# Gated cross-attention and quantised feed-forward on one core: the feed-forward moved from one batch behind the attention to two

## The chip, the core and the metric

The program runs on one core of a Trainium2 chip. The core has five engines that run at the same time, each with its own list of instructions that it takes strictly in order: TensorE (PE, matrix products; its weight loads are listed as PEld), VectorE (DVE), ScalarE (ACT), GpSimd (POOL) and SyncE (SP, which here only issues DMA transfers). They wait for one another through semaphores. PE writes into PSUM, eight banks of 2 KB per partition; everything else lies in SBUF. The metric is the device time of one launch in microseconds (us).

## What is computed

Eight batches of 256 rows and 512 columns pass through a gated cross-attention and then a gated feed-forward whose activations are rounded to 8 bits and whose weights are signs times a mean:

```python
x = x + tanh(g_xattn[0]) * mha(layernorm(x), ctx, ctx)      # 16 heads of 32, causal
x = x + tanh(g_ffn[0])   * ffn(layernorm(x))

def bit_linear(x, w, b, dim):
    n = x / sqrt(mean(x * x) + 1e-6) * dim ** -0.5
    s = 127 / max(max|n|, 1e-5)                               # one scale per row
    return (clip(round(n * s), -128, 127) / s) @ (sign(w) * mean|w|).T + b

ffn = bit_linear(gelu(bit_linear(x, w1, b1, 512)), w2, b2, 2048)   # 512 -> 2048 -> 512
```

The softmax is exact in the sense that each row's largest score is subtracted before the exponential.

## The kernel before

All five engine programs are written by hand, one Python function per piece of work, and a `step` function per engine sets the order. A batch has two blocks of 128 rows (`t`), 16 heads taken in 8 pairs (`p`) and 4 groups of 128 columns (`g`).

**Attention of one batch.** q and k are kept as stacks of a rounded part and a remainder, made on ACT (`q_high` L703, `k_high`) and DVE (`q_low`, `k_low`) and turned by DMA transposes that SP issues. PE makes the 16 heads' scores (L868 to L873) into four slots of PSUM, DVE reads each slot and takes the row maxima (`row_max` L1173), `split_max` packs them, PE turns them (`turn_max` L879), and DVE copies them into the stack (`spread_max` L1191, L1194), so that a second product (`shifted` L894, L895) gives scores with the maximum already subtracted. ACT takes the exponential (`exp` L754), POOL zeroes what is above the diagonal (`mask_probs` L599), PE multiplies by v (`times_v` L908), ACT copies that to SBUF (`keep_oT` L765), PE turns it back (`turn_back` L922), DVE divides by the row sums (`scale_att` L1201, L1205), and POOL or DVE adds it to x (`x_mid`, L610, L1214). k's scale comes from `k_largest` on DVE (L1133), a PE product that spreads it over the partitions (`spread_k` L846), and `k_largest_all` (L1139). The scores of heads 0 to 13 of the next batch are made during the attention of this one and at its end; heads 14 and 15 later.

**Feed-forward of one batch.** DVE takes the statistics of x_mid (`y_group`, `y_stats`, `y_centre`), a limit per row and rounds to y_int (L1232 to L1268); POOL gives the gain and the scale cut in three bf16 parts (`gain_of_y` L558, `split_dq` L562 to L571). PE turns y_int and those parts (`turn_y` L935, L939), ACT copies them out (L731, L778). Then PE makes eight products `up` (L954, L958), alternately into two banks `ps_f`, and ACT takes the gelu of each (L738). ACT sums squares (L744), DVE takes the largest |h| of each half row block (`largest_h` L1274), POOL works out the scale (`rms_gain`, `rms_limit`, L525 to L546), DVE and POOL round h (`round_h` L1280, L552), SP issues four transposes of h, PE multiplies by w2 (`down` L971, L974), ACT scales the sum out of PSUM (`keep_down` L771) and POOL adds x_mid (`finish` L579).

**The order.** Step n does the feed-forward products of batch n-1 beside the end of batch n's scores, then the attention of batch n, and ends with `down` of batch n-1 and with the whole y chain of batch n, which step n+1 needs at once. Step 0 is attention alone, step 8 feed-forward alone. On every engine steps 1 to 4 are a loop of two rounds with two steps each (`pipeline` L112); inside it a wait counts in a register (`hold` L82). Steps 0 and 5 to 8 are written out. On SP the loop covers other steps. Weights are loaded and their signs and sums taken by ACT and DVE during steps 0 and 1.

Of the kernel before, what the change touches and what calls it, by code (L numbers as in the profile page):

```python
# [32 lines left out]
BF16 = mybir.dt.bfloat16  # L33
# [5 lines left out]
P = 128  # L39
# [11 lines left out]
PARTS = 3  # L51
STACKED = 16 * NT
HALF = H // 2
EARLY = 14
LONE = EARLY - 2

# [11 lines left out]
DVE_LINKS = 42  # L68
POOL_LINKS = 17
ROUND16 = 1536.0  # L70


class Batch:


    def __init__(self, n, half, parity):
        self.n, self.half, self.par = n, half, parity

        self.second = not isinstance(n, int) or n + 2 < B


def hold(eng, passed, sem, value):  # L82


    eng.wait_ge(sem, value)
    if not isinstance(value, int):
        eng.sem_inc(passed, 1)


class Chain:  # L90
# [3 lines left out]
    def __init__(self, eng, passed, sem, per_round):  # L94
        self.eng, self.passed, self.sem, self.per_round = eng, passed, sem, per_round
        self.base, self.count = 0, 0

    def mark(self, ins):

        self.count += 1  # L100
        ins.then_inc(self.sem, 1)
        return self.base + self.count

    def wait(self):

        self.eng.wait_ge(self.sem, self.base + self.count)

    def hold(self, value=None):

        hold(self.eng, self.passed, self.sem, self.base + self.count if value is None else value)  # L110

    def link(self, ins):  # L112

        self.mark(ins)
        self.hold()


def pipeline(eng, step, chain=None, first=1, last=B - 2):


    for n in range(first):
        step(Batch(n, n // 2, n % 2), attn=True, ffn=n > 0, prep=True)
    rounds = (last + 1 - first) // 2
    before = chain.count if chain else 0
    with eng.Fori(0, rounds) as i:
        if chain:
            chain.base, chain.count = chain.per_round * i + before, 0
        step(Batch(2 * i + first, i + first // 2, 1), attn=True, ffn=True, prep=True)
        step(Batch(2 * i + first + 1, i + first // 2 + 1, 0), attn=True, ffn=True, prep=True)
        if chain:  # L130
            assert chain.count == chain.per_round, chain.count
    if chain:
        chain.base, chain.count = before + rounds * chain.per_round, 0
    for n in range(last + 1, B - 1):
        step(Batch(n, n // 2, n % 2), attn=True, ffn=True, prep=True)
# [1332 lines left out]
```

## Time and profile before

| what | value |
|---|---|
| three timed runs | 452.25 us median (445.1, 452.25, 453.74) |
| the profiled execution | 446.62 us, its span 444.5 us |
| mean granted TensorE clock in the span | 0.919 of full speed |
| busy: PE, DVE, ACT, POOL | 315.3, 291.2, 248.1, 225.8 us |
| DMA | 46.76 MB, 105 GB/s mean over the span |

The profile shows one execution. Busy times of the engines overlap; no engine is busy for more than 71% of the span, so a share of busy time alone does not tell what bounds it. PE's share counts a matmul longer while the clock that the throttle grants is low. In the order fences below, a row is an instruction in program order on one engine: line, operation, output tile, input tiles, shape, and xN where N equal ones follow one another; line numbers of the kernel before and of the changed kernel differ.

### The profile page before, as it was taken

What the parts mean: (1) busy time and instruction counts of PE and PEld (TensorE: products, weight loads), DVE (VectorE), ACT (ScalarE), POOL (GpSimd) and SP (SyncE); (2) the same over time, 40 slices, a digit from 0 to 9 for tenths busy, and PEclk for the clock granted to TensorE, in tenths of its full rate; (3) what the DMA queues carried; (4) which work ended last, traced back from release to release, by engine and by line L of the source; (5) the groups of instructions that cost most, each with busy time, mean ns of one, the idle gap of its engine ahead of it and who ended that gap; (6) DMA issues with size and microseconds to landing.
All of it is one profiled execution on the core that took longest, in us unless ns stands there. A gap on an engine that the chain in (4) does not pass through costs nothing.

```text
span 444.5 us, 6846 instructions
## 1 busy us (share of the span) xinstructions
PE 315.3 (71%) x1994; PEld 165.6 (37%) x1994; DVE 291.2 (66%) x704; ACT 248.1 (56%) x362; POOL 225.8 (51%) x397
## 2 busy tenths in 40 slices
PE   0045485835887779786987598769877797798657
PEld 0013253311553245433543255325532463344222
DVE  2757855748488956897389748985888357614532
ACT  1862586326844667185735864487446653864460
POOL 8200222324484448455566448556755475567551
PEclk9999578886999889988898989999998899989999
DMA  4999870254256540927065514562564321022123
GB/s 184 398 198 331 172 116 1 46 145 95 49 70 146 128 87 14 193 82 138 0 125 158 109 32 88 147 142 49 73 164 86 58 43 39 15 49 47 49 47 94
DMA packets 112617, 46.76 MB, mean 105 GB/s; under 512 B 103760, under 2 KB 103760, under 8 KB 112080
## 3 DMA queue, kind: packets, MB, share of 16 engines
q1 hardware_dynamic: 109904, 38.07, 40.5%
q10 hardware_dynamic: 2688, 8.39, 5.1%
q8 instruction: 12, 0.20, 0.2%
q14 instruction: 13, 0.11, 0.1%
HBM read 17.05 MB, written 4.19 MB: 48 GB/s over the span
## 4 chain that ended last, share of the span: by engine, by line
PE 25%; POOL 15%; DVE 15%; ACT 14%; issue 13%; SPq 10%; DMA 6%; POOLq 1%; ACTq 0%; DVEq 0%
SPq L369 9%; PE ps_f L954 5%; PE ps_f L974 5%; PE ps_q L908 5%; DMA x_in<-in_x 4%; POOL pT L599 4%; ACT junk L744 3%; POOL h_int L552 3%; ACT pT L754 3%; PE ps_s L894 2%; ACT q_src L703 2%; DVE neg_max L1173 2%; ACT h L738 2%; DVE xn L1118 2%; DVE mag_part L1294 1%
## 5 line engine op out<-in xcount | busy, mean ns | idle before, releaser
L954 PE MATMUL ps_f<-w_sign,yT 128*128 128x512 f16 x256 | 73.2, 413 | 26.4 <-ACT h L738 26.4
L1173 DVE TENSOR_REDUCE neg_max<-ps_s 128x3 f32<-128x384 f32 x128 | 65.8, 552 | 36.6 <-PE ps_s L873 36.3
L754 ACT ACTIVATE pT<-ps_s,exp_scale 128x768 f32<-128x768 f32 x64 | 57.6, 901 | 54.1 <-PE ps_s L895 50.5
L599 POOL TENSOR_SCALAR_AFFINE_SELECT pT<-pT 128x256 f32<-128x256 f32 x128 | 51.8, 429 | 63.8 <-ACT pT L754 61.4
L908 PE MATMUL ps_q<-pT,v_aug 128*64 128x256 f32 (+1 forms) x512 | 61.8, 367 | 4.6 <-POOL pT L599 4.1
L974 PE MATMUL ps_f<-w_sign,hT 128*128 128x512 f16 x256 | 61.1, 389 | 3.0 <-DMA hT<-h_int 3.0
L738 ACT ACTIVATE h<-ps_f,dq_y 128x512 f32<-128x512 f32 x64 | 42.3, 681 | 20.4 <-PE ps_f L958 20.1
L868 PE MATMUL ps_s<-k_stack,q_stack 96*128 96x128 f16 x128 | 30.2, 236 | 27.5 <-DMA k_stack<-k_src 18.8
L894 PE MATMUL ps_s<-q_stack,k_stack 128*128 128x256 f16 x128 | 31.5, 299 | 25.3 <-ACT pT L754 24.4
L954 PEld LDWEIGHTS ps_f<-w_sign,yT 128*128 128x128 f16 x256 | 24.2, 104 | 61.4 <-ACT h L738 34.7
L908 PEld LDWEIGHTS ps_q<-pT,v_aug 128*64 128x64 f32 x512 | 33.6, 148 | 29.3 <-issue 13.4
L1274 DVE TENSOR_REDUCE amax_h<-h 128x1 f32<-128x1024 f32 x32 | 38.2, 1211 | 7.4 <-ACT h L738 7.4
L873 PE MATMUL ps_s<-mask,ident_b 128*128 128x256 bf16 x128 | 38.6, 302 | 0.0
L870 PE MATMUL ps_s<-k_stack,q_stack 96*128 96x256 f16 x128 | 38.3, 299 | 0.0
L974 PEld LDWEIGHTS ps_f<-w_sign,hT 128*128 128x128 f16 x256 | 25.4, 101 | 31.9 <-DMA hT<-h_int 3.4
L765 ACT ACTIVATE oT<-ps_q 128x256 f32<-128x256 f32 x64 | 24.3, 381 | 18.6 <-PE ps_q L908 18.6
L744 ACT ACTIVATE junk<-h 128x1024 bf16<-128x1024 f32 x32 | 33.6, 1051 | 0.3
L1201 DVE RECIPROCAL inv_sum<-ps_f 128x8 f32<-128x8 f32 x32 | 6.5, 203 | 38.3 <-PE ps_f L922 38.3
L525 POOL TENSOR_SCALAR w_h<-ssq 128x1 f32<-128x1 f32 x16 | 4.9, 308 | 49.1 <-ACT junk L744 49.0
L552 POOL TENSOR_SCALAR h_int<-h,qs_h 128x1024 f16<-128x1024 f32 x23 | 27.3, 1189 | 2.0
L922 PE MATMUL ps_f<-ident_f,oT 128*128 128x128 f32 x128 | 25.1, 287 | 4.0 <-ACT oT L765 2.7
L868 PEld LDWEIGHTS ps_s<-k_stack,q_stack 96*128 96x128 f16 x128 | 13.2, 103 | 39.1 <-DMA k_stack<-k_src 19.5
(136 smaller groups left out, 620.7 us busy)
## 6 DMA issues: line engine op xcount, KB each, us to landing
x_in<-in_x SPq DMA_DIRECT2D x8, 512.0 KB, 4.3
v_in<-in_ctx SPq DMA_DIRECT2D x8, 512.0 KB, 4.0
out_y<-y_out SPq DMA_DIRECT2D x16, 256.0 KB, 2.5
h<-in_w1T ACTq DMA_DIRECT2D x2, 1024.0 KB, 11.7
h<-in_w2T ACTq DMA_DIRECT2D x2, 1024.0 KB, 7.9
h_int<-in_w1T ACTq DMA_DIRECT2D x1, 1024.0 KB, 14.1
hT<-in_w1T ACTq DMA_DIRECT2D x1, 1024.0 KB, 16.1
h_int<-in_w2T ACTq DMA_DIRECT2D x1, 1024.0 KB, 12.4
```

Source lines behind the costliest of these rows:

```text
L369: sp.dma_start_transpose(stacked[:, heads, t * P:(t + 1) * P], src[:, t, heads, :].rearrange("p h e -> p (h e)")).then_inc(done[half], 16)
L552: pool.tensor_scalar(h_int[t][:, cols], h[t][:, cols], qs_h[:, t:t + 1], ROUND16, ALU.mult, ALU.add).then_inc(h_int_ready, 1)
L599: last = pool.affine_select(out=diag, in_=diag, pattern=[[0, 2], [1, P]], compare_op=ALU.is_ge, fill=0.0, base=0, channel_multiplier=-1)
L738: act.activation(h[t][:, part * 512:(part + 1) * 512], ps_f[k % 2][:, :], ACT.Gelu, scale=dq_y[:, t:t + 1]).then_inc(gelu_done, 1)
L744: act.activation(junk[:, cols], h[t][:, cols], ACT.Square, accum_out=ssq[:, t, half:half + 1]).then_inc(ssq_done, 1)
L754: act.activation(pT[p % 4][:], ps_s[0][:, :, 0:CAUSAL], ACT.Exp, scale=exp_scale[b.par][:]).then_inc(exp_done, 1)
L868: pe.matmul(s[:, 0:P], q[:, 0:P], k[:, 0:P], start=True, stop=False, skip_group_check=True)
L894: pe.matmul(s[:, 0:S], k[:, 0:P], q[:, 0:S], start=True, stop=True)
L908: last = pe.matmul(ps_q[p % 2][2 * HD * j:2 * HD * (j + 1), 0, queries], v_aug[:, k, 2 * p + j, :], pT[p % 4][:, j, keys], start=k == 0, s ...
L954: pe.matmul(ps_f[k % 2][:, :], yT[:, c, t, :], w1_sign[:, c, cols], start=c == 0, stop=False)
L974: last = pe.matmul(bank, hT[t][:, i, :], w2_sign[:, i, :], start=False, stop=i == NI - 1)
L1173: dve.tensor_reduce(neg_max[:, :, ORDER[i]], score_bank(i)[:, 0:CAUSAL].rearrange("p (s k) -> p s k", k=P), AX.X, ALU.max, negate=True).th ...
```

## The change

The feed-forward of batch f = n-2, and not n-1, stands in step n; y of batch n-1 is finished in step n. There are ten steps: 0 and 1 are attention alone, 2 to 7 attention of batch n with the feed-forward of batch n-2, 8 and 9 feed-forward of batches 6 and 7 alone. `down` of a batch's second row block moves behind the start of the next step, `down` of batches 6 and 7 goes into the banks of the scores. Preparation of q and k runs two batches ahead, all eight transposes of a batch are issued at a step's start, and x_in and x_mid have three buffers, dq_y and dq_h two. Loops, `Batch`, `hold` and `pipeline` are gone: every wait is on a constant. turn_y, the spread of k's maximum and dq's parts use the banks `ps_q` and no longer `ps_f`.

```diff
-class Batch:
...
-def pipeline(eng, step, chain=None, first=1, last=B - 2):
...
-        x_in = [sb(f"x_in{i}", [P, NT, D]) for i in range(2)]
+        x_in = [sb(f"x_in{i}", [P, NT, D]) for i in range(3)]
...
+        k_all_ps = ps_q[0][:, 1, 0:P]
...
+        steps = range(B + 2)
+        last_attn = B - 1
+        alone = B - 2
...
         @engines.sync
...
+            for n in steps:
+                f = n - 2
+                if n + 2 < B:
+                    load_x(n + 2)
+                    load_v(n + 2)
+                if n + 1 < B:
+                    turn_qk(n + 1)
...
+                if f >= 0:
+                    for t in range(NT):
+                        move_h(f, t)
...
         @engines.gpsimd
...
+            for n in steps:
+                f, y = n - 2, n - 1
+                attn, ffn = n < B, n >= 2
+                if attn:
+                    copy_v(n)
+                if 1 <= f <= alone:
+                    finish(f - 1, 1)
+                if ffn:
+                    add_b2(f)
+                if 0 <= y < B:
+                    gain_of_y(y)
+                if ffn:
+                    rms_gain(f, 0)
+                    rms_limit(f, 0)
+                    round_h(f, 0)
+                    rms_back(f, 0)
+                if 1 <= y < B:
+                    split_dq(y)
...
+                if attn:
+                    mask_probs(n, 0)
...
         @engines.scalar
...
+            for n in steps:
...
+                    keep_oT(n, 2)
+                    if after < B:
+                        q_high(after)
+                    exp(n, 5)
...
+                    keep_oT(n, 4)
+                    if after < B:
+                        k_high(after)
+                    exp(n, 7)
+                    if ffn:
+                        keep_down(f, 0)
...
         @engines.tensor
...
+            for n in steps:
...
+                if 1 <= f <= alone:
+                    down(f - 1, 1, 0)
+                    down(f - 1, 1, 1)
...
+                if attn:
+                    turn_max(n)
+                if ffn:
+                    up(f, 6)
+                if n + 2 < B:
+                    spread_k(n + 2)
+                if ffn:
+                    up(f, 7)
```

Three places of the order follow, each in a step in the middle of the run.

POOL, before, a written-out step from the first statistics of h to the masks of the first pairs (L599):

```order
L525 TENSOR_SCALAR w_h<-ssq 128x1
L527 TENSOR_TENSOR gain_h<-w_h,minus_half 128x1
L533 TENSOR_SCALAR lim_h<-amax_h,gain_h 128x1
L536 TENSOR_SCALAR lim_h<-amax_h,gain_h,lim_h 128x1
L538 TENSOR_TENSOR inv_h<-lim_h,minus_one 128x1
L539 TENSOR_SCALAR qs_h<-inv_h,gain_h 128x1
L546 TENSOR_SCALAR dq_h<-lim_h,w_scale 128x1
L552 TENSOR_SCALAR h_int<-h,qs_h 128x1024
L599 AFFINE_SELECT pT<-pT 128x2x128 x6
```

The same place in the changed kernel (masks are L523, the rounding of h L478, the parts of dq L492 to L501):

```order
L483 TENSOR_TENSOR gain_y<-w_y,minus_half 128x2
L450 TENSOR_SCALAR w_h<-ssq 128x1
L452 TENSOR_TENSOR gain_h<-w_h,minus_half 128x1
L458 TENSOR_SCALAR lim_h<-amax_h,gain_h 128x1
L461 TENSOR_SCALAR lim_h<-amax_h,gain_h,lim_h 128x1
L463 TENSOR_TENSOR inv_h<-lim_h,minus_one 128x1
L464 TENSOR_SCALAR qs_h<-inv_h,gain_h 128x1
L478 TENSOR_SCALAR h_int<-h,qs_h 128x1024
L470 TENSOR_SCALAR dq_h<-lim_h,w_scale 128x1
L492 TENSOR_SCALAR inv_dq<-inv_y,inv_w 128x2
...
L501 TENSOR_TENSOR dq_parts<-rest_dq,dq_parts 128x6
L523 AFFINE_SELECT pT<-pT 128x2x128 x4
```

The gain of y and the five instructions of dq's parts, which stood at the end of a step before, now stand ahead of the first mask, on both sides of h's chain.

DVE, before, from the packing of the maxima to the largest |h| of the second row block (L1274 is `largest_h`, L1133 `k_largest`):

```order
L1180 TENSOR_TENSOR neg_max<-neg_max 128x16
L1184 CAST max_hl<-neg_max 128x2x16
L1186 TENSOR_TENSOR max_hl<-neg_max,max_hl 128x2x16
L1274 TENSOR_REDUCE amax_h<-h 128x1
L1191 COPY maxT<-ps_s 32x256
L1194 COPY q_stack<-maxT 32x1024
L1194 COPY q_stack<-maxT 32x3072
L1280 TENSOR_SCALAR h_int<-h,qs_h 128x1024
L1133 TENSOR_REDUCE k_amax<-v_in 128x1
L1274 TENSOR_REDUCE amax_h<-h 128x1 x2
```

In the changed kernel, from the stack's copies on (L1227 is `largest_h`, L1079 `k_largest`, L1235 the rounding of h; between the packing and these stands a `y_group`):

```order
L1139 COPY q_stack<-maxT 32x3072
L1079 TENSOR_REDUCE k_amax<-v_in 128x1
L1227 TENSOR_REDUCE amax_h<-h 128x1
L1176 BN_AGGR mv_y<-bn_y 128x2 x2
...
L1188 TENSOR_SCALAR xc<-x_mid,mv_y 128x512 x2
...
L1227 TENSOR_REDUCE amax_h<-h 128x1
L1085 TENSOR_REDUCE k_top<-ps_q 128x1
L1202 TENSOR_SCALAR lim_y<-amax_y,gain_y 128x1 x2
...
L1221 TENSOR_SCALAR y_int<-xc,qs_y 128x512 x2
L1210 TENSOR_SCALAR dq_y<-lim_y,w_scale 128x2
L1235 TENSOR_SCALAR h_int<-h,qs_h 128x1024
```

k's maximum now stands ahead of both maxima of h's first row block, and the y chain of the other batch between them and the rounding of h.

PE, before, the end of the gelu phase and the first pair (L879 turns the maxima, L908 is `times_v`, L846 spreads k's maximum):

```order
L879 MATMUL ps_s<-ident_h,max_hl 32x128 x2
L954 MATMUL ps_f<-w_sign,yT 128x512 x4
L958 MATMUL ps_f<-b_parts,dq_partsT 128x512
...
L908 MATMUL ps_q<-pT,v_aug 64x256 x2
L908 MATMUL ps_q<-pT,v_aug 64x128 x2
L846 MATMUL ps_f<-ident_f,k_amax 128x128
```

The same place in the changed kernel (L812 turns the maxima, L894 and L896 are `up`, L781 spreads k's maximum, L826 is `shifted`):

```order
L812 MATMUL ps_s<-ident_h,max_hl 32x128 x2
L894 MATMUL ps_f<-w_sign,yT 128x512 x4
L896 MATMUL ps_f<-b_parts,dq_partsT 128x512
L781 MATMUL ps_q<-ident_f,k_amax 128x128
L894 MATMUL ps_f<-w_sign,yT 128x512 x4
L896 MATMUL ps_f<-b_parts,dq_partsT 128x512
L826 MATMUL ps_s<-q_stack,k_stack 128x256
```

The spread of k's maximum stood behind the first `times_v`; it now stands ahead of the last `up`.

## Rows read from the trace of the kernel before

**Rows 1.** ScalarE's timeline, L778, five of eight: start us, us, engine line op.

```profile
86.76 0.36 ACT L778 ACTIVATE dq_partsT<-ps_f 9x256 bf16<-9x256 bf16 x1
...
285.07 0.36 ACT L778 ACTIVATE dq_partsT<-ps_f 9x256 bf16<-9x256 bf16 x1
...
329.27 0.36 ACT L778 ACTIVATE dq_partsT<-ps_f 9x256 bf16<-9x256 bf16 x1
...
376.34 0.36 ACT L778 ACTIVATE dq_partsT<-ps_f 9x256 bf16<-9x256 bf16 x1
...
418.02 0.36 ACT L778 ACTIVATE dq_partsT<-ps_f 9x256 bf16<-9x256 bf16 x1
```

**Rows 2.** Timelines of PE, DVE, POOL and ACT after batch 5's attention.

```profile
320.83 3.62 PE L974 MATMUL ps_f<-w_sign,hT 128*128 128x512 f16 x16
...
323.23 0.47 DVE L1223 BATCH_NORM_STATS2 bn_y<-x_mid 128x6 f32<-128x128 f32 x2
...
324.26 0.37 DVE L1232 BATCH_NORM_AGGREGATE mv_y<-bn_y 128x2 f32<-128x24 f32 x2
...
326.87 0.88 DVE L1268 TENSOR_SCALAR y_int<-xc,qs_y 128x512 f16<-128x512 f32 x2
...
328.20 0.21 POOL L571 TENSOR_TENSOR dq_parts<-rest_dq,dq_parts 128x6 bf16<-128x6 f32 x1
...
328.77 0.60 ACT L731 ACTIVATE yT<-ps_f 128x512 f16<-128x512 f16 x1 [0.33 <-PE ps_f L939]
```

**Rows 3.** ScalarE's timeline in steps 5 and 7: next batch's q, first exponentials.

```profile
290.67 2.00 ACT L703 ACTIVATE q_src<-xn 128x1024 f16<-128x1024 f32 x2 [0.18 <-DVE xn L1118]
...
299.43 0.90 ACT L754 ACTIVATE pT<-ps_s,exp_scale 128x768 f32<-128x768 f32 x1
...
388.55 0.90 ACT L754 ACTIVATE pT<-ps_s,exp_scale 128x768 f32<-128x768 f32 x1
```

**Rows 4.** Windows in steps 5, 6: us, busy PE, PEld, DVE, ACT, POOL, PEclk, DMA.

```profile
284.00:329.00 45.00, 35.69 (x251) 19.57 (x252) 35.08 (x87) 28.27 (x44) 28.77 (x49) 1.00 0.52 104
348.80:350.40 1.60, 1.60 (x10) 0.87 (x10) 0.69 (x2) 0.00 (x0) 0.77 (x2) 0.55 0.04 10
```

**Rows 5.** VectorE's timeline in step 5: maxima, packing, the stack's copies, k's maximum.

```profile
290.56 1.01 DVE L1173 TENSOR_REDUCE neg_max<-ps_s 128x3 f32<-128x384 f32 x2
...
293.88 0.16 DVE L1180 TENSOR_TENSOR neg_max<-neg_max 128x16 f32<-128x16 f32 x1
...
295.96 1.30 DVE L1194 COPY q_stack<-maxT 32x1024 f16<-32x1024 f16 x2
...
299.18 1.21 DVE L1133 TENSOR_REDUCE k_amax<-v_in 128x1 f32<-128x1024 f32 x1
```

**Rows 6.** POOL and PE in step 5: h's limit, first mask, first values.

```profile
296.08 1.33 POOL L536 TENSOR_SCALAR lim_h<-amax_h,gain_h,lim_h 128x1 f32<-128x1 f32 x1
...
300.66 0.78 POOL L599 TENSOR_SCALAR_AFFINE_SELECT pT<-pT 128x256 f32<-128x256 f32 x2
...
301.49 0.87 PE L908 MATMUL ps_q<-pT,v_aug 128*64 128x256 f32 x8
...
308.62 0.36 POOL L536 TENSOR_SCALAR lim_h<-amax_h,gain_h,lim_h 128x1 f32<-128x1 f32 x1
```

**Rows 7.** PE's timeline in step 6: shifted scores after an idle stretch, first values.

```profile
347.01 0.39 PE L894 MATMUL ps_s<-q_stack,k_stack 128*128 128x256 f16 x1 [2.66 <-ACT pT L754]
...
348.83 1.55 PE L908 MATMUL ps_q<-pT,v_aug 128*64 128x256 f32 x8
```

**Rows 8.** Start of the program: ACT, DVE, ACT.

```profile
43.19 0.90 ACT L754 ACTIVATE pT<-ps_s,exp_scale 128x768 f32<-128x768 f32 x1 [8.12 <-PE ps_s L895]
...
48.68 2.28 DVE L1294 TENSOR_REDUCE mag_part<-hT 128x1 f32<-128x2048 f32 x1
...
100.89 2.00 ACT L703 ACTIVATE q_src<-xn 128x1024 f16<-128x1024 f32 x2 [8.71 <-DVE xn L1118]
```

**Rows 9.** End of the program: ACT's last square.

```profile
428.92 1.06 ACT L744 ACTIVATE junk<-h 128x1024 bf16<-128x1024 f32 x1
```

More of the change, by code:

```diff
@@ L54 @@
 EARLY = 14
+AHEAD = 10
 LONE = EARLY - 2
@@ L101, in mark, with wait @@
         ins.then_inc(self.sem, 1)
[L102 to L110, printed above, removed]
+        return self.count
+    def wait(self, value=None):
+        self.eng.wait_ge(self.sem, self.count if value is None else value)
     def link(self, ins):
         self.mark(ins)
-        self.hold()
-def pipeline(eng, step, chain=None, first=1, last=B - 2):
[L121 to L135, printed above, removed]
-    step(Batch(B - 1, (B - 1) // 2, 1), attn=True, ffn=True, prep=False)
-    step(Batch(B, B // 2, 0), attn=False, ffn=True, prep=False)
+        self.wait()
 def build(nc, x, ctxT, ctx, g_xattn, g_ffn, w1T, b1, w2T, b2, out):
@@ L471, in _ @@
+            for f in (alone, last_attn):
+                for t in range(NT):
+                    store(f, t)
             for t in range(NT):
@@ L833, in step @@
-                if ffn and attn:
-                    keep_down(1)
-            pipeline(act, step, last=B - 4)
+                        gelu(f, k)
+                    square(f, 0, 0)
+                    gelu(f, 3)
+                    square(f, 0, 1)
+                    gelu(f, 4)
+                    gelu(f, 5)
+                    if not attn:
+                        square(f, 1, 0)
+                    gelu(f, 6)
+                    gelu(f, 7)
+                    if not attn:
+                        square(f, 1, 1)
@@ new lines, in _ @@
+            row_max(0, 8, 9)
+            for n in steps:
+                f, y, after = n - 2, n - 1, n + 2
+                attn, ffn, prep, prep2 = n < B, n >= 2, n + 1 < B, n + 2 < B
+                if attn:
+                    row_max(n, 10, 11, 12, 13, 14, 15)
+                    split_max(n)
+                if prep:
+                    scale_exp(n + 1)
+                if 0 <= y < B:
+                    sums = y_group(y, 3)
+                if attn:
+                    spread_max(n)
+                if n == 0:
+                    q_low(1)
+                    k_low(1)
+                    sum_weights(3)
+                if prep2:
+                    k_largest(after)
@@ L1437, in step @@
[L1437 to L1440 removed]
+                    if f == last_attn:
+                        finish(alone, 1)
+                        finish(f, 0)
+                        finish(f, 1)
+                    continue
+                if prep2:
+                    stats1(after)
+                if ffn:
+                    largest_h(f, 1, 1)
+                if n and prep:
+                    row_max(n + 1, 0, 1)
```

1079 lines of the change are left out of this document (490 added, 589 removed).

## The prediction, made before the changed kernel ran

> **What bounds the kernel now.** I read ScalarE's timeline first, for one mark per step: the copy of dq's parts, which opens the gelus of a step. The reader sees it at 285.07, 329.27, 376.34 and 418.02, so the written-out steps 5, 6 and 7 last 44.2, 47.1 and 41.7 us; the four steps of the loop take 285.07 - 86.76 = 198.3 [rows 1]. 8.71 of those are one idle stretch of ScalarE in step 1, which waits for the normalised x [rows 8]; without it a loop step takes 47.4. Second, the timelines of four engines behind one attention. `down` ends at 320.83 + 3.62 = 324.45, and the mark of the next step comes at 329.27: 4.8 us in which the y chain runs alone, DVE's statistics at 324.26 to y_int's end at 327.75, POOL's parts until 328.41, then PE and ScalarE [rows 1, 2]. Third, the gelu phase: mark to first exponential is 299.43 - 285.07 = 14.4 in step 5, with a q_src of 2.00 inside, and 388.55 - 376.34 = 12.2 in step 7, where no next q is made [rows 1, 3]. Fourth, the attention: the first values follow the exponential by 2.1 (301.49), and `down` starts 19.3 later [rows 2, 3, 6]. Last the windows: in 45 us of step 5 PE is busy 35.7 and DVE 35.1 [rows 4]. No engine is full; each step is a chain of 2.2 to 4.8 (seam), 12 to 14 (gelus), 2, 19 and 4 us, and DVE has 10 us to give in it.
>
> **The change, part by part.** I count a step from the end of `down` of the second row block, b.
>
> Seam: y is finished earlier, so behind b there remain, on ScalarE, keep_down, two copies yT at 0.60 and the mark [rows 2]. Estimate: mark at b + 2.2. The lower end is 0.9 (parts to mark now, 328.41 to 329.27), the upper 4.8 (nothing gained) [rows 1, 2]. Gain 2.6 a step.
>
> q_high leaves the gelus: 12.2 in place of 14.4, so the first exponential could come at b + 14.4. It goes between exponentials 4 and 5, and k_high between 6 and 7. ScalarE is busy 28.3 of 45 [rows 4], so this costs the attention between 0 and 2.0; I take 0.8, since the exponentials there already wait for other engines most of the time.
>
> spread_k moves ahead of the last `up`, so PE now waits there for DVE's k_largest, and behind it wait the last gelu and the shifted scores. DVE's queue laid end to end: scores 14 and 15 stand behind the third `up`, ready at about b + 6.3 (now their maxima start 5.5 after the mark, behind the 3 us of the normalising [rows 1, 5]; I take 4.1 after it). Maxima 1.0 to 7.3; packing 0.5; y_group 1.03 (323.23 to 324.26); the turn on PE, now covered by a reduce of h, is waited for, 1.2 by estimate; then the stack's copies 1.6 to 11.7; k's maximum 1.21 to 12.9 [rows 2, 5]. The product spreads at 13, and the last `up` needs some 2 us more than without that wait: exponential at b + 16.4. If h comes late the wait costs nothing (0); if DVE is 1 us later throughout, 3. Taken: 2.
>
> POOL's queue before the first mask. DVE goes on: first half of h to 14.0, y's statistics and centring (half of the 3.5 of [rows 2]) to 15.7, second half of h to 16.9. From the second limit to the first mask POOL now takes 300.66 - 296.08 = 4.6 with its rounding of h [rows 6]; the changed order adds dq's five instructions, 326.87 to 328.41 = 1.5 [rows 2]. 16.9 + 4.6 + 1.5, and 0.8 to the values (300.66 to 301.49), gives 23.8; where the second limit takes 0.36, as at 308.62, and not 1.33 [rows 6], 22.9. I take 22.9. Without that queue the values would start at 16.4 + 2.1 = 18.5: a hole of 4.4 on PE. Bounds: 0 (POOL early) and 5.3. The first rounding, masks 1 and 2 and norm1(n+2) queue behind it, but PE waits for the same POOL and loses nothing further.
>
> The Trainium skill, page "SBUF — State Buffer", section "Who interferes with whom", says that VectorE copies and tensor_scalars in their two-port modes and GpSimd shut each other out for a whole instruction. The 1.33 at 296.08, which ends with the stack's copies begun at 295.96, agrees, and the 0.36 at 308.62 shows the same instruction free. In the changed order the rounding of y and h on DVE stands beside POOL's chain; by that rule the sum would be about 1 us a step higher, 6 us in all.
>
> Loop registers: written-out steps 5 and 6 mean 45.6 against 47.4 in the loop; this 1.8 is already in the numbers above, since all my rows are from written-out steps. One rounding of half a row block leaves POOL for good and DVE does only its old half: nothing, POOL has 16 us free [rows 4]. SP's eight transposes at the step's start, three buffers, other PSUM banks: nothing, covered by the 14 us before PE wants the next heads; without that cover the first heads of the next batch come late and PE fills with values instead.
>
> A full step: 22.9 + 19.3 + 0.9 (scores 10 and 11, bias product) + 3.6 (`down`) + 0.8 = 47.5; with the bounds 46.3 to 49.5. That is no shorter than a loop step: the seam, q_high and the registers win some 6, the spread and the masks give as much back.
>
> Start: the first exponential is at 43.19 now. DVE's q_low, k_low and one weight sum (until 48.68 + 2.28 = 51.0 [rows 8]) and k's third maximum will stand ahead of PE's first shifted scores: about 50. Attention 0 with its weight work took 86.76 - 43.19 - 4.8 = 38.8 [rows 1, 2, 8]; a second attention from exponential to b takes 324.45 - 299.43 = 25.0 [rows 2, 3]; with 2.2 for the mark, the first gelus start at 50 + 38.8 + 25.0 + 2.2 = 116. Bounds: 109 (exponential at 43.2 after all) and 127 (one more idle stretch like the 8.71, and two weight sums in the way).
>
> End: step 6 makes no next q and k: 47.5 - 2 (spread) - 2 (ScalarE's pieces) = 43.5. Step 7 until its attention ends: 41.7 - 3.6 - 4.8 + 3 (mask hole without the spread) = 36.3. Tail: `down` 3.6, mark 2.2, gelus of batch 6 alone 428.92 - 418.02 = 10.9, 2.2 for the next mark, and from there the 444.5 - 418.02 = 26.5 that the last feed-forward takes now, plus 2 for the downs of batch 6 between its products [rows 1, 9]: 47.4.
>
> Sum: 116 + 4 x 47.5 + 43.5 + 36.3 + 47.4 = 433.2 of span, and 446.62 - 444.5 = 2.1 around it: 435.3, against 446.62 of the profiled execution. The median of the runs is 452.25, 5.6 above that execution, so a median may stand a little above the sum: **437 us**.
>
> **The rivals.** *A, the masks don't wait.* If DVE reaches the second half of h by b + 13 (the turn of the maxima is ready in time, gelus come earlier), POOL is through when the exponential comes; then the values start near 18.5. For it: DVE's 10 free us [rows 4]. Against: everything on DVE stands in one queue between scores 15 and POOL's limit. Time: 437 - 4 x 4.4 - 2 x 3 = 413. Chance 0.18.
>
> *B, slower: the hole lowers TensorE's clock.* In step 6 PE stood idle 2.66 before 347.01; the values behind that took 1.55, at a granted clock of 0.55 in that stretch, near the lower of its two levels (1.2 and 2.4 GHz), where 0.87 was taken in step 5 at full clock [rows 4, 6, 7]. A hole of 4.4 before the values comes in each of six steps. If all eight pairs of a step then run at 1.55, that is 8 x 0.68 = 5.4 a step: 437 + 6 x 5.4 = 469. It ends above 452.25 from 2.5 us a step. Against: in step 6 the clock was back after one pair, and the hole comes with scores in front of it. The Trainium skill, "TensorE: Matmul & The Clock Gate", section "HAM oscillation — how this bites in real kernels", says that waits between dense stretches of products throttle the clock anew in every round; the trace agrees for one pair, not for a whole attention. Chance 0.14.
>
> *C, no change: the start is longer.* Two attentions share weights, maxima and loads on DVE and ScalarE; the first gelus at 127 and not at 116: 448. For it: the 8.71 of idle time and the exponentials that wait for weight sums at the start [rows 8]. Chance 0.20.
>
> **How the numbers follow.** The forecast holds 0.48; its own range, from the bounds of the steps, is 430 to 447. The range must leave out no more than 2 in 10: it takes in most of A and all of C, from 411 to 456, and leaves out B and the lower edge of A. 2% of the median is 9 us, about what runs that spread from 445.1 to 453.74 can tell: faster is below 443.2, slower above 461.3. Faster: A 0.18 and five sixths of the forecast, 0.40: 0.58. Slower: most of B, 0.11. The rest, C and the edges, is 0.31.
>
> **What would show it.** In the changed profile: the mark 2 to 2.5 behind the end of `down`; the first gelu mark near 116; four steps near 47.5 from mark to mark; PE's longest wait of a step named after POOL's mask, 4 us before the first values, with POOL in dq's parts just before; a second wait of about 2 before the spread of k's maximum, named after DVE's k_amax; values at 0.87 behind the hole (B: 1.55). Wrong would be: masks that start with the exponential (A), a first mark beyond 122 (C), a `down` that waits for transposes, or a wait for x or v at a step's start, for which I have set nothing.

## The result: slower by 3.2%

| | median us | runs | 
|---|---|---|
| before | 448.38 | 10 (445.1 to 453.74) |
| changed | 462.08 | 10 (457.75 to 464.0) |

The ratio is 1.032, 95% interval 1.026 to 1.037. The forecast was 437, the range 411 to 456; 462 lies above it. The profiled execution of the changed kernel took 463.97 us, with a span of 462.3 and a mean granted clock of 0.893 (before: 444.5 and 0.919).

The marks first: ScalarE's copy of dq's parts, six of eight, which answer to [rows 1].

```profile
119.27 0.36 ACT L714 ACTIVATE dq_partsT<-ps_q 9x256 bf16<-9x256 bf16 x1
...
221.86 0.36 ACT L714 ACTIVATE dq_partsT<-ps_q 9x256 bf16<-9x256 bf16 x1
...
271.98 0.36 ACT L714 ACTIVATE dq_partsT<-ps_q 9x256 bf16<-9x256 bf16 x1
...
324.30 0.36 ACT L714 ACTIVATE dq_partsT<-ps_q 9x256 bf16<-9x256 bf16 x1
...
372.16 0.36 ACT L714 ACTIVATE dq_partsT<-ps_q 9x256 bf16<-9x256 bf16 x1
...
416.49 0.36 ACT L714 ACTIVATE dq_partsT<-ps_q 9x256 bf16<-9x256 bf16 x1
```

From 271.98 to 324.30 a step lasts 52.3, from 221.86 to 271.98 it lasts 50.1; the two steps before these repeat the pattern with 52.4 and 50.2. 47.5 was forecast, and none of the four is shorter than 50. Batch 6's step takes 47.9, batch 7's 44.3, and the tail 462.3 - 416.5 = 45.8.

What one step is made of, on PE in the step from 221.86: the spread of k's maximum, the second shifted pair, two equal products of the next scores, the first two pairs' values, the third, and the bias product that opens the last `down` (columns as in [rows 6]; in brackets the idle time ahead and what ended it).

```profile
232.69 0.32 PE L781 MATMUL ps_q<-ident_f,k_amax 128*128 128x128 f32 x1 [1.54 <-DVE k_amax L1079]
...
237.08 0.28 PE L826 MATMUL ps_s<-q_stack,k_stack 128*128 128x256 f16 x1 [2.67 <-ACT pT L676]
...
237.42 0.22 PE L801 MATMUL ps_s<-k_stack,q_stack 96*128 96x128 f16 x1
...
237.74 0.31 PE L801 MATMUL ps_s<-k_stack,q_stack 96*128 96x128 f16 x1
...
242.81 1.55 PE L840 MATMUL ps_q<-pT,v_aug 128*64 128x256 f32 x8 [4.33 <-POOL pT L523]
...
245.04 1.55 PE L840 MATMUL ps_q<-pT,v_aug 128*64 128x256 f32 x8
...
250.32 0.87 PE L840 MATMUL ps_q<-pT,v_aug 128*64 128x256 f32 x8
...
266.36 0.38 PE L914 MATMUL ps_f<-w_part,offset 128*128 128x512 f16 x1
```

The wait of 1.54 for DVE's k_amax and the hole of 4.33 behind POOL's mask are there. The two pairs behind the hole take 1.55 each, the third 0.87 [rows 6, 7]. From 242.81 to the bias product at 266.36 the attention takes 23.6, and to the first product behind it, at 266.58, 23.8; the forecast has 21.0 for the second stretch (19.3, 0.9 for two scores and the bias product, 0.8 for ScalarE's pieces).

The granted clock along the same stretch (length, then busy PE, PEld, DVE, ACT, POOL, then the clock as a share of full speed, DMA):

```profile
238.20:244.00 5.80, 1.47 (x10) 0.77 (x8) 5.67 (x12) 0.32 (x1) 5.16 (x13) 0.50 0.49 93
244.00:246.00 2.00, 2.00 (x14) 0.97 (x12) 1.66 (x7) 0.85 (x2) 0.15 (x1) 0.50 0.00 0
246.00:249.40 3.40, 3.40 (x19) 1.67 (x16) 0.00 (x0) 3.40 (x8) 1.58 (x4) 0.72 0.00 0
249.40:261.00 11.60, 10.09 (x90) 6.57 (x88) 7.50 (x17) 8.44 (x13) 8.26 (x18) 1.00 0.00 0
261.00:265.30 4.30, 3.79 (x22) 1.90 (x20) 4.16 (x11) 1.52 (x4) 0.97 (x3) 0.60 0.65 122
265.30:270.00 4.70, 4.66 (x27) 2.65 (x28) 3.41 (x9) 0.00 (x0) 3.20 (x3) 1.00 0.25 88
```

The clock stands at half, which is 1.2 GHz, from 238 on, through the hole and the first two pairs, is 0.72 on the mean while they end, and falls a second time near the end of the attention. The product at 237.74 is already slower (0.31) than the equal one at 237.42 (0.22), so the first fall comes ahead of the hole of 4.33, behind idle times of 1.54 and 2.67 us with 1.7 us of products between them; the hole prolongs it. The wait of 2.67 for the exponential alone does not decide it: step 5 of the kernel before has the same wait, and the product behind it runs at full clock (0.28; behind 2.66 in step 6 it takes 0.39 [rows 7]).

```profile
300.39 0.28 PE L894 MATMUL ps_s<-q_stack,k_stack 128*128 128x256 f16 x1 [2.66 <-ACT pT L754]
```

Ahead of the second fall PE waited 1.51 for DVE's row maxima.

What ended the hole, on DVE, ScalarE and POOL: the second maximum of h; the first exponential; the rounding of h, the last of dq's parts, the first two masks.

```profile
235.32 1.21 DVE L1227 TENSOR_REDUCE amax_h<-h 128x1 f32<-128x1024 f32 x1
```

```profile
236.13 0.90 ACT L676 ACTIVATE pT<-ps_s,exp_scale 128x768 f32<-128x768 f32 x1
```

```profile
238.63 1.62 POOL L478 TENSOR_SCALAR h_int<-h,qs_h 128x1024 f16<-128x1024 f32 x1 [0.20 <-POOL qs_h L464]
...
241.82 0.21 POOL L501 TENSOR_TENSOR dq_parts<-rest_dq,dq_parts 128x6 bf16<-128x6 f32 x1
241.98 1.49 POOL L523 TENSOR_SCALAR_AFFINE_SELECT pT<-pT 128x256 f32<-128x256 f32 x4
```

The rounding starts 2.1 behind h's maximum, and its end at 240.25 is followed by 1.7 us of dq's scale and parts before the masks may start. The exponential had been there since 236.13 + 0.90 = 237.03.

The end of the attention in the step before, DVE and PE: remainders of q, a rounding of h, remainders of k, the row sums of group 2, and PE's last turns.

```profile
205.32 2.05 DVE L1071 TENSOR_TENSOR q_src<-xn,q_src 128x512 f16<-128x512 f32 x2
...
208.79 0.74 DVE L1235 TENSOR_SCALAR h_int<-h,qs_h 128x1024 f16<-128x1024 f32 x1
...
211.43 1.40 DVE L1109 SCALAR_TENSOR_TENSOR k_src<-v_in,k_scale,k_src 128x512 f16<-128x512 f32 x2
212.75 0.20 DVE L1146 RECIPROCAL inv_sum<-ps_f 128x8 f32<-128x8 f32 x1
```

```profile
213.55 0.92 PE L854 MATMUL ps_f<-ident_f,oT 128*128 128x128 f32 x4 [1.98 <-DVE att L1150]
...
215.75 4.32 PE L917 MATMUL ps_f<-w_sign,hT 128*128 128x512 f16 x16
```

PE stands idle for 1.98 us until the division of group 2 is done, which queued behind 2.05 us of q's remainders and 1.40 of k's; `down` behind it then takes 4.32 in place of 3.62 [rows 2]. Two of the four full steps go like this one. In the other two, the step from 221.86 among them, the clock falls already behind the 1.51 for the row maxima, the last pairs run slowly, and PE then waits only 0.6 ahead of the last turns.

### The profile page after: what moved, and what is told of

Its sections match the earlier page's. It is cut to its first block, busy times and chain, and to the rows that moved or that the text cites. A ratio compares the mean times of both kernels' runs of the same rounds, so it can differ in the third digit from the quotient of the medians.

```text
span 462.3 us, 6194 instructions
## 1 busy us (share of the span) xinstructions
PE 319.3 (69%) x1994; PEld 172.7 (37%) x1994; DVE 289.1 (63%) x713; ACT 243.9 (53%) x358; POOL 212.4 (46%) x387
## 4 chain that ended last, share of the span: by engine, by line
PE 46%; DVE 22%; POOL 10%; issue 9%; ACT 5%; DMA 4%; SPq 3%; POOLq 0%; ACTq 0%
PE ps_f L917 10%; PE ps_f L894 9%; PE ps_q L840 8%; DVE neg_max L1118 6%; PE ps_s L826 3%; SPq L326 2%; PE ps_f L896 2%; DVE q_src L1071 2%; PE ps_f L854 2%; PE ps_s L806 2%; PE ps_s L803 2%; DMA hT<-h_int 2%; DVE q_stack L1139 2%; DMA b_row<-in_b 2%; POOL pT L523 2%
## 5 line engine op out<-in xcount | busy, mean ns | idle before, releaser
L840 PE MATMUL ps_q<-pT,v_aug 128*64 128x256 f32 (+1 forms) x512 | 68.4, 398 | 30.7 <-POOL pT L523 30.5
L523 POOL TENSOR_SCALAR_AFFINE_SELECT pT<-pT 128x256 f32<-128x256 f32 x128 | 54.5, 451 | 69.2 <-ACT pT L676 68.2
L894 PE MATMUL ps_f<-w_sign,yT 128*128 128x512 f16 x256 | 67.3, 386 | 10.3 <-ACT yT L650 6.2
L840 PEld LDWEIGHTS ps_q<-pT,v_aug 128*64 128x64 f32 x512 | 36.3, 160 | 58.3 <-POOL pT L523 35.8
L917 PE MATMUL ps_f<-w_sign,hT 128*128 128x512 f16 x192 | 49.2, 408 | 1.0 <-DMA hT<-h_int 1.0
L826 PE MATMUL ps_s<-q_stack,k_stack 128*128 128x256 f16 x128 | 33.5, 314 | 22.7 <-ACT pT L676 22.7
L1227 DVE TENSOR_REDUCE amax_h<-h 128x1 f32<-128x1024 f32 x32 | 38.6, 1213 | 10.0 <-ACT h L662 10.0
L483 POOL TENSOR_TENSOR gain_y<-w_y,minus_half 128x2 f32<-128x2 f32 x8 | 6.5, 817 | 72.9 <-DVE w_y L1185 72.9
L806 PE MATMUL ps_s<-mask,ident_b 128*128 128x256 bf16 x128 | 39.7, 310 | 0.0
L894 PEld LDWEIGHTS ps_f<-w_sign,yT 128*128 128x128 f16 x256 | 24.3, 99 | 38.9 <-ACT yT L650 9.9
L534 POOL TENSOR_TENSOR x_mid<-x_in,att 128x256 f32<-128x256 f32 x24 | 17.4, 724 | 29.9 <-DVE att L1150 29.9
L917 PEld LDWEIGHTS ps_f<-w_sign,hT 128*128 128x128 f16 x192 | 20.3, 107 | 26.0 <-issue 8.3
```

What stands on the lines that cost most here:

```text
L523: last = pool.affine_select(out=diag, in_=diag, pattern=[[0, 2], [1, P]], compare_op=ALU.is_ge, fill=0.0, base=0, channel_multiplier=-1)
L806: pe.matmul(diag, ident_b[:], mask[:, None, :].to_broadcast((P, 2, P)), start=False, stop=True, skip_group_check=True).then_inc(scores_rea ...
L826: pe.matmul(s[:, 0:S], k[:, 0:P], q[:, 0:S], start=True, stop=True)
L840: last = pe.matmul(ps_q[p % 2][2 * HD * j:2 * HD * (j + 1), 0, queries], v_aug[:, k, 2 * p + j, :], pT[p % 4][:, j, keys], start=k == 0, s ...
L894: pe.matmul(ps_f[k % 2][:, :], yT[:, c, t, :], w1_sign[:, c, cols], start=c == 0, stop=False)
L917: last = pe.matmul(bank, hT[t][:, i, :], w2_sign[:, i, :], start=False, stop=i == NI - 1)
```

## The experiments

All are edits of the changed kernel, except one of the kernel before. Times are medians; the changed kernel has 462.08. The kernel before came to 447.8 to 450.4 beside the experiments, so differences of some 2 us between two experiments tell nothing. In the diffs, lines that only move are shown once at each place.

**1. dq's parts behind the masks.**

```diff
-                if 1 <= y < B:
+                if not attn and 1 <= y < B:
                     split_dq(y)
...
                     mask_probs(n, 0)
                     mask_probs(n, 1)
+                    if 1 <= y < B:
+                        split_dq(y)
```

> The five instructions of dq's parts go behind the masks of the first two pairs on POOL; nothing else moves. Theory (the first values wait for POOL's queue, fed late by DVE, and the hole in front of them lowers TensorE's clock): the hole of 4.4 us shrinks by the 1.4 us that the five instructions take, in six steps, so 8 to 10 us less than the changed kernel's 462. Rival (the wait ahead of the spread of k's maximum sets the step): 0. Rival (the clock is low for another reason): the 8 us, and the first two pairs' values stay at 1.55.

Measured: 446.26, ratio to before 0.9996 (0.995 to 1.004); 15.8 less, more than the 8 to 10 expected. The hole on PE:

```profile
236.87 1.55 PE L842 MATMUL ps_q<-pT,v_aug 128*64 128x256 f32 x8 [2.98 <-POOL pT L523]
```

2.98 in place of 4.33: that is the 1.4 expected. But a full step lasts 47.8, 2.3 to 4.5 less: behind the shorter hole the second pair takes 1.29 to 1.37, where one row shows it whole, and not 1.55, and in all four full steps the attention from the first values to the bias product takes 22.7, where it took 23.6 to 24.9. So 1.4 us of POOL's queue cost up to three times as much.

**2. The spread of k's maximum back behind the gelus.**

```diff
-                if n + 2 < B:
-                    spread_k(n + 2)
                 if ffn:
                     up(f, 7)
...
                 next_scores(0)
+                if n + 2 < B:
+                    spread_k(n + 2)
                 times_v(n, 0)
```

> The spread of k's maximum goes back from before the last up to just before the first values. Theory: the first exponential comes 1.0 to 1.5 us earlier, but the first values wait for POOL's queue all the same, so the time changes by less than 3 us (the wait of 1.5 in front of the spread is covered by the hole). Rival (that wait is on the path): 1.5 us in each of five steps, 7 us less.

Measured: 460.22, 1.9 less. In three of four full steps the exponential comes 12.4 behind the mark and no longer 14.3, the first values as before 21.0, and the hole takes up the difference:

```profile
235.67 0.42 PE L781 MATMUL ps_q<-ident_f,k_amax 128*128 128x128 f32 x1
241.63 1.55 PE L840 MATMUL ps_q<-pT,v_aug 128*64 128x256 f32 x8 [5.54 <-POOL pT L523]
```

5.54 in place of 4.33. The wait ahead of the spread is covered; POOL's queue sets the first values.

**3. The remainders of q and k at the step's start.**

```diff
                 if attn:
-                    row_max(n, 10, 11, 12, 13, 14, 15)
+                    row_max(n, 10, 11)
+                    if n and prep:
+                        q_low(n + 1)
+                    row_max(n, 12, 13)
+                    if n and prep:
+                        k_low(n + 1)
+                    row_max(n, 14, 15)
...
-                if prep2:
-                    q_low(after)
...
-                if prep2:
-                    k_low(after)
```

> The remainders of q and k (q_low, k_low on DVE, 3.4 us a step) go from the attention's second half to DVE's idle time at the next step's start. Theory: the division by the row sums of groups 2 and 3 comes earlier, PE's stop of 1.5 to 2 us before the last turns goes, and the dip of its clock behind it; 2 to 4 us in each of four steps, 8 to 16 us less. Rival (the end of the attention is long because of the clock alone): less than 2 us less. Rival (DMA transposes of q and k then come late): slower, up to 3 us a step.

Measured: 448.40, ratio to before 1.004 (0.999 to 1.008); 13.7 less. The first values still come 21.0 behind the mark; from there to the bias product it is 21.1 to 21.2 in all four full steps, with both first pairs still at 1.55, and a step lasts 47.8. The last turns (the four of one row) no longer wait for DVE, and no wait for row maxima is left in the attention:

```profile
252.06 0.44 PE L854 MATMUL ps_f<-ident_f,oT 128*128 128x128 f32 x2 [1.05 <-ACT oT L685]
...
253.35 0.87 PE L854 MATMUL ps_f<-ident_f,oT 128*128 128x128 f32 x4
```

Step 6, which gets a batch's remainders at its start and had none in its attention, and step 7, in which the edit changes nothing, are 1.4 and 1.2 shorter as well. Their third pair follows the first by 7.8 and 6.3, where it was 8.2 and 7.6, which is the clock's share; and in step 6 of the changed kernel `down` waits 1.02 us for a transpose of h (at 366.75), which it does not do here.

**4. PE kept busy in front of the first values.**

```diff
+            def keep_busy(count):
+                for _ in range(count):
+                    pe.matmul(ps_q[1][:, 1, :], ident_h[:], w1_sign[:, 0, 0:S], start=True,
+                              stop=True, skip_group_check=True)
...
                 shifted(n, 0)
+                if ffn:
+                    keep_busy(12)
                 shifted(n, 1)
                 next_scores(0)
+                if ffn:
+                    keep_busy(24)
                 times_v(n, 0)
```

> PE gets 12 needless matmuls of 128x256 before the second shifted pair and 24 before the first values, in the steps with a feed-forward; results of these are read by nobody. The waits stay. Theory (the idle time in front of the first values lowers the clock, and the low clock costs 1.5 to 2.5 us in the first two pairs and the first half of down): values at 0.87, 9 to 14 us less in all. Rival (the clock has nothing to do with the idle time): values stay at 1.55, and the time grows by up to 3 us a step, as the extra matmuls at the lower clock outlast the hole.

Measured: 453.71, 8.4 less, just short of the 9 expected. Nothing waits less: the first values come 20.9 to 21.0 behind the mark as before. In five of six steps they take 0.87; the fourth of them:

```profile
288.07 2.78 PE L945 MATMUL ps_q<-w_sign,ident_h 128*128 128x256 f16 x24
292.89 0.87 PE L840 MATMUL ps_q<-pT,v_aug 128*64 128x256 f32 x8 [2.04 <-POOL pT L523]
294.13 0.87 PE L840 MATMUL ps_q<-pT,v_aug 128*64 128x256 f32 x8
```

Two of the four full steps keep 0.87 for both pairs; in the other two the second pair falls to 1.27 and 1.38. So the low clock belongs to the idle time, and extra work alone wins time; why the second pair still falls in two steps is open.

**5. Both causes at once, two ways.** First, edits 1 and 3 together.

> The changed kernel with dq's parts behind the second mask and the remainders of q and k at the step's start, and nothing else. Apart they took off 15.8 and 13.7 us. Theory (two causes, but each end has a clock dip that the other shares in part): 20 to 28 us less than 462, 434 to 442. If the two were the same time counted twice: 446.

Measured: 437.77, 24.3 less (15.8 and 13.7 apart), ratio to before 0.976 (0.965 to 0.986): two causes with a small share in common. Then edits 3 and 4 together, which leave POOL's queue as it is.

> The changed kernel with the 12 and 24 needless matmuls that keep PE busy in front of the first values, and with the remainders of q and k at the step's start. The hole before the first values and the wait ahead of the spread stay as they are. Theory (the forecast's steps were right but for two things it left out, the clock that falls in the hole and the division by row sums that waits for the remainders): steps of 45.5 to 46.5 from mark to mark, and 433 to 440, the forecast's own sum. Rival (a third thing is missing): 444 or more, about what each of the two gave alone.

Measured: 440.85, 0.9 above the upper end that was given. Steps are 47.4, 47.4, 47.4 and 46.1, where 45.5 to 46.5 was expected. In the last of them the clock stays up throughout:

```profile
280.32 0.87 PE L840 MATMUL ps_q<-pT,v_aug 128*64 128x256 f32 x8 [2.04 <-POOL pT L523]
281.55 0.87 PE L840 MATMUL ps_q<-pT,v_aug 128*64 128x256 f32 x8
...
299.81 0.38 PE L914 MATMUL ps_f<-w_part,offset 128*128 128x512 f16 x1
```

From 280.32 to 299.81 it is 19.5, and 19.7 to `down` at 300.02, where the forecast has 21.0: at full clock it counted 1.3 too much. In the other three the clock still falls near the second pair, and it is 20.8, or 21.0 to `down`. No third cause is needed within a full step. The program's span of 439.1 lies 5.9 above the 433.2 of the forecast, by 3.8 in the tail, 1.9 in step 6, 1.2 at the start and 0.8 in step 7, less 1.8 in the full steps.

**6. h first.** Both maxima of h ahead of k's maximum and y on DVE, h's chain ahead of y's gain on POOL, with edits 1 and 2; on DVE and POOL:

```diff
                 if ffn:
                     largest_h(f, 0, 0)
+                    largest_h(f, 0, 1)
+                if prep2:
+                    k_largest(after)
                 if 0 <= y < B:
                     y_stats(y, sums)
                     y_centre(y)
...
+                if ffn:
+                    round_h(f, 0)
                 if 0 <= y < B:
                     y_limit(y)
...
                     rms_back(f, 0)
+                if 0 <= y < B:
+                    gain_of_y(y)
```

> h goes ahead of the rest in front of the first values: on DVE both maxima of h's first half rows stand ahead of k's maximum and the y chain, and the rounding of h ahead of y's limit; on POOL h's chain stands ahead of y's gain, dq's parts stand behind the second mask, and on PE the spread of k's maximum stands just ahead of the first values. Theory (the first values wait for POOL's queue, and that for DVE's): POOL has rounded h when the exponential comes, the first values follow it by 2.0 to 3.0 us in place of 6.7, the exponential comes 1.9 us earlier, and the clock dips at the start of the attention go: 6 to 8 us in each of six steps, 462 - 40 = 420 to 428. Rival (the first values then wait for the spread of k's maximum, whose product and reduce now stand right ahead of them): 3 to 4 us a step, 440.

Measured: 438.95, outside what the theory gave and near the rival's 440. But the hole, 1.7 to 2.6 long in the full steps, still ends with POOL's mask and not with k's spread: the exponential comes 12.4 behind the mark, the values 4.7 behind that, where 2 to 3 was expected, since the rounding, h's scale back and y's gain all precede the mask. And the clock dips stay, 1.55 in the first pair of every step. Steps are 45.7 to 46.3. With edit 3 on top:

> The same with the remainders of q and k in DVE's idle time at the step's start. Theory: the two causes are at different ends of the attention and add up: 2 to 3 us in each of four steps below the run without it, 410 to 420. Rival (what remains at the end is the clock behind the hole): no more than 3 us in all.

Measured: 428.67, ratio to before 0.956 (0.946 to 0.966). Edit 3 takes off 10.3; in the profiled executions 2.5 of it at the start (the first mark 115.0 and not 117.5) and 1.2 to 1.8 in each full step, less than the 2 to 3 expected. The total lies 9 above the upper end; the first pairs are still at 1.55 in all six steps.

**7. The first mask ahead of h's rounding.** On top of 6: mask 0 before `round_h` on POOL, y's gain behind mask 1, h's rounding ahead of y's statistics on DVE, the spread of k's maximum between the first two shifted pairs on PE.

> On POOL the first mask stands ahead of the rounding of h, and y's gain and dq's parts behind the second; on DVE h's maxima and its rounding stand ahead of y's statistics; the spread of k's maximum lies between the first two shifted pairs, q's and k's remainders at the step's start. Theory (whatever POOL does ahead of the first mask is paid in full, and a hole shorter than 1 us leaves the clock up): values 2 to 2.6 us behind the exponential and at 0.87, 428.7 of the run before with h first and remainders at the start, less 2 us of hole and 2 us of clock in six steps: 405 to 415. Rival (down of the first half then waits for h's transposes, since h is rounded later): the hole moves behind the second pair, 424 to 430.

Measured: 440.19, 11.5 more than without. The first values do come 2.8 behind the exponential, in five of six steps with no wait of PE right ahead of them, but not at 0.87. They take 1.33 to 1.55; in the step shown PE has waited 2.38 for k's maximum ahead of the spread, and the products behind that wait are already slow. And then:

```profile
228.18 1.49 PE L847 MATMUL ps_q<-pT,v_aug 128*64 128x256 f32 x8
...
237.70 0.29 PE L808 MATMUL ps_s<-k_stack,q_stack 96*128 96x128 f16 x1 [3.64 <-DVE neg_max L1125]
```

PE waits 3.64 us for a row maximum. So a short hole does not by itself leave the clock up; the kernel before shows it too, with values at 1.55 behind a hole of 0.73 (at 207.72, experiment 9). I had named the transposes of h as the rival, and the place is right but not the cause: DVE comes to these maxima only at 237.1, behind y's whole chain, which waits 1.51 for y's gain from POOL, h's second maxima and x's statistics. With the hole closed, DVE's queue is next. A milder form, only h's scale back and y's gain behind the masks:

> The kernel with h first and remainders at the start (428.7), with the scale back of h and y's gain behind the first two masks on POOL, no needless matmuls. Theory (what POOL does ahead of the first mask is paid in full, and a shorter hole lowers the clock less): the first values 1.1 us earlier, 1 to 3 us less in each of six steps, 411 to 422. Rival (y's limit on DVE, which now waits for the gain, holds up the next maxima): 426 or more.

Measured: 428.24, no change from 428.67: the rival. Values come 0.8 to 0.9 earlier, and DVE's wait gives it back:

```profile
222.46 0.34 DVE L1209 TENSOR_SCALAR lim_y<-amax_y,gain_y 128x1 f32<-128x1 f32 x2 [1.59 <-POOL gain_y L483]
```

**8. Edit 6 with PE kept busy** (12 and 12 needless products).

> The kernel with h first and remainders at the start (428.7), with 12 needless matmuls of 128x256 on PE before the second shifted pair and 12 before the first values. Waits stay. Theory (what is left at the attention's start is a hole of 2.5 us and the clock that falls in it): values at 0.87, 1.5 to 2.5 us less in each of six steps, 414 to 420. Rival (clock not tied to idle time): no change or up to 6 us more.

Measured: 420.59, ratio to before 0.945 (0.934 to 0.955), the best of all, 8.1 less than without; values at 0.87 in all six steps, full steps 43.7. This is 0.6 above the upper end given. Whether needless products would win time in the kernel before as well was not run.

**9. The kernel before, loops written out.**

```diff
-    with eng.Fori(0, rounds) as i:
...
+    for n in range(first, last + 1):
+        step(Batch(n, n // 2, n % 2), attn=True, ffn=True, prep=True)
```

> The kernel before, with its loops written out and nothing else changed. Theory (a loop step lasts 47.4 and a written-out one 45.6 because register waits lengthen each link): 1.8 us in each of four steps, 5 to 9 us less than before, about 1 to 2%. Rival (the steps of the loop differ for other reasons, the clock at their start among them): within 3 us of before.

Measured: 448.10, ratio to before 0.998 (0.989 to 1.006). Loop registers cost nothing that shows in the time. Its steps 3 and 4 take 44.5, but its step 5, which took 44.2 before, takes 47.8. The windows of step 4 and step 5, each from the mark to the exponential (the clock is the third number from the end):

```profile
234.65:249.30 14.65, 9.83 (x50) 4.16 (x48) 12.96 (x24) 12.16 (x18) 8.61 (x11) 1.00 0.49 118
...
279.15:295.70 16.55, 11.49 (x50) 4.55 (x48) 14.64 (x25) 12.19 (x19) 9.73 (x12) 0.90 0.53 119
```

14.65 at full clock, 16.55 at 0.90. Over whole steps the clock is 1.00 in steps 3 and 4 and 0.93 in step 5; in the unchanged kernel it is 1.00 in step 5 alone and 0.89 to 0.94 in steps 1 to 4 and 6. So the steps of 44 are those at full clock and the longer ones those with a dip, in either form of the kernel; step 3 of the unchanged kernel has its first pairs at 1.55 (columns as above):

```profile
207.72 1.55 PE L908 MATMUL ps_q<-pT,v_aug 128*64 128x256 f32 x8 [0.73 <-POOL pT L599]
...
210.25 1.55 PE L908 MATMUL ps_q<-pT,v_aug 128*64 128x256 f32 x8
...
215.83 0.87 PE L908 MATMUL ps_q<-pT,v_aug 128*64 128x256 f32 x8
...
229.64 3.62 PE L974 MATMUL ps_f<-w_sign,hT 128*128 128x512 f16 x16
```

## Why the prediction was wrong, by its own steps

The sum against the profiled execution: start 116 against 119.3 (+3.3); four full steps 190 against 205.0 (+15.0); step 6 43.5 against 47.9 (+4.4); step 7 with `down` and mark 42.1 against 44.3 (+2.2); tail from batch 6's mark 41.6 against 45.8 (+4.2). Together +29, from 433.2 to 462.3.

- **Seam, gelus, spread, POOL's queue: right.** From `down`'s end at 220.07 the mark came 1.8 later (2.2 forecast), the exponential 16.1 (16.4), the first values 22.7 (22.9), with the hole of 4.3 (4.4) and the wait of 1.5 (2). Experiments 1, 2 and 6 move them as their mechanism says.
- **The attention behind the first values: the step that failed.** "A full step: 22.9 + 19.3 + ..." counts 21.0 from the first values to `down` (19.3 of step 5 taken over unchanged, 0.9, and 0.8 for what moved). Measured: 23.8 and 25.3 in turn, with `down` at 3.6 and 4.3 instead of 3.6. Two things are in the difference.
  - The larger is VectorE's, and the sum has it at nothing. The remainders of q (2.05 us) left the gelu phase and stand in the attention; those of k (1.40) stood there before too (1.55 at 312.82), but one group earlier. I put all that moved into the attention on ScalarE (0.8) and left out VectorE's queue. Nor does "DVE does only its old half" hold: DVE rounds 9 half row blocks of h in the kernel before and 16 in the changed one, and one such rounding (0.74 at 208.79) is new to its queue in the attention; no experiment takes that one away. PE waits for row maxima and divisions behind this queue, and the clock falls again. Experiment 3, which moves the remainders alone, takes 3.5 us off a full step on the mean and leaves 47.8, where 47.5 was forecast.
  - The other is rival B's mechanism at a smaller size: the clock is low in every step, but for two pairs and half a `down`, some 2 us by estimate, not for all eight pairs and 5.4 (experiments 1 and 4). I gave it 0.14 as an alternative, where it belonged into the sum. The 19.3 came from step 5, the one step of the kernel before at full clock throughout, while step 3 of the same profile, with two pairs at 1.55, takes 21.9 (207.72 to `down` at 229.64); so "the clock was back after one pair" was read from step 6 alone. That experiment 3 comes so near the forecast with this dip still in it is luck: at full clock the stretch takes 19.7 (experiment 5), and the 1.3 counted too much stood against it (0.8 for ScalarE among it, and the bias product, which the 19.3 holds already and the 0.9 counts again). The first fall comes ahead of the hole, so "the hole lowers the clock" is only half of it.

  Edits 3 and 4 together, which undo most of both, give the 21.0 of the forecast in three of the four full steps, and 440.85.
- **"Written-out steps mean 45.6 against 47.4 in the loop": wrong as a price of registers.** Experiment 9 finds none; the steps differ by the clock.
- **Start: near.** The exponential came at 49.6 (50). The rest of +3.3 I did not take apart; part of it may be chance, since experiment 1, whose edit acts only later, has its first mark at 121.6 and its first exponential at 51.2.
- **Step 6 and step 7: 4.4 and 2.2 short.** Both carry the dip of the clock in their first two pairs, which their terms left out. In step 6 `down` waits 1.02 for a transpose of h besides, one of the signs of being wrong for which nothing was set. How the rest divides is open.
- **Tail: 4.2 short.** From batch 6's mark to batch 7's it is 15.1, where 13.1 was counted, and from there to the end 30.7, where 28.5 was. Batch 7's gelus wait first for dq's parts on POOL and then, with the clock down, for `up`; then `down` of batch 6 stands between them. PE and ScalarE at batch 7's opening:

```profile
430.75 0.28 PE L871 MATMUL ps_q<-ident_b,dq_parts 128*9 128x128 bf16 x2 [3.47 <-POOL dq_parts L501]
...
432.01 1.70 PE L894 MATMUL ps_f<-w_sign,yT 128*128 128x512 f16 x4 [0.99 <-ACT yT L650]
...
438.23 3.62 PE L917 MATMUL ps_s<-w_sign,hT 128*128 128x512 f16 x16
```

```profile
434.18 0.69 ACT L662 ACTIVATE h<-ps_f,dq_y 128x512 f32<-128x512 f32 x1 [2.27 <-PE ps_f L896]
...
442.96 0.69 ACT L662 ACTIVATE h<-ps_f,dq_y 128x512 f32<-128x512 f32 x1 [2.34 <-PE ps_f L896]
```

- **Rival A** did not happen; the queue it spoke of is real, and experiment 6 shows what it costs: with it shortened the lag of two is 2.0% faster than before (ratio 0.980, 0.969 to 0.991), and with the remainders moved as well 4.4%. **Rival C** did not happen: the first mark is at 119.3, not 127.
- The Trainium skill, "TensorE: Matmul & The Clock Gate", section "HAM oscillation — how this bites in real kernels": waits between dense stretches of products throttle the clock anew each round. Here the trace agrees, in every step with a feed-forward and an attention and, in the four full steps, at two places (granted clock 0.50 and 0.60 in the windows above); a sum by it would have come out nearer than the one without.
- The Trainium skill, "SBUF — State Buffer", section "Who interferes with whom": a VectorE tensor_scalar in a two-port mode and a GpSimd instruction shut each other out, and the one that starts first keeps the ports. Here the trace agrees: POOL's rounding of h took 1.62 where it began 0.12 us behind DVE's rounding of h (238.63 and 238.51), and 1.12 at 204.90, where no such instruction of DVE was under way. That is 0.5 us a step, inside the 22.7, where the prediction had 1 us a step by that rule.

## What to carry to other kernels

A hole on TensorE can cost more than its length, as here: price what runs behind it at the lower clock too, and take durations that you carry over from a step in the same state, not from the fastest one of the profile. When work moves between stages, write down for every engine what now stands ahead of the instruction that the critical engine waits for; here the remainders on VectorE and dq's parts on GpSimd turned a useful reordering into a loss, for with these two moved alone the changed kernel is 2.4% faster than before (experiment 5). The lag of two batches itself was no loss: with h first as well it is 4.4% faster than before.

## What was not expected of the hardware

The remainders of k are cheap or dear by their company. In the attention they take 1.40 for two; moved to the step's start, beside GpSimd's addition of the bias to x_mid, they take 4.12, and that addition 2.80 where it took 2.36 (experiment 6 with edit 3, DVE and POOL):

```profile
248.26 4.12 DVE L1111 SCALAR_TENSOR_TENSOR k_src<-v_in,k_scale,k_src 128x512 f16<-128x512 f32 x2
```

```profile
249.04 2.80 POOL L514 TENSOR_TENSOR x_mid<-x_mid,b_gated 128x1024 f32<-128x1024 f32 x1
```

Both read two tiles from SBUF. The 4.12 is close to the 1.40 and the 2.80 one behind the other; that one of the two stood still for the other is an estimate from these rows. It did no harm there, since DVE waited afterwards for the scores anyway. The remainders of q show the same: 1.28 for two at the step's start in the same run, and 2.05 in the attention of the changed kernel, where they begin 0.4 us behind POOL's rounding of h (205.32 and 204.90). And 24 to 36 needless products a step made a kernel faster three times, by 7.6 to 8.4 us (experiments 4, 5 and 8).
